# A fused embedding, attention and feed-forward layer: the second normalisation on ScalarE

### What does this kernel compute?

```python
h = concat(patches(x) @ W_embed + b_embed + pos_embed, txt)     # 64 x 273 x 256
# attention
xn = layernorm(h)
q, k, v = xn @ Wq.T, xn @ Wk.T, xn @ Wv.T
y = softmax(q @ k.T) @ v + xn
h = h + y / norm(y)                                             # h_mid in the kernel
# feed-forward
z = layernorm(h)                                                # the second normalisation
h = h + (silu(z @ wg.T) * (z @ wu.T)) @ wd.T
# layernorm(h) = (h - mean) / sqrt(var + 1e-5), over the last axis
```

### Which lines change?

GpSimd makes `-mean * rstd` for the second normalisation also, with a buffer and a semaphore for each of the two normalisations. ScalarE writes `z_norm = h_mid * rstd + (-mean * rstd)` as an activation with a scale and an offset for each row. In ScalarE's list it stands ahead of the two copies of down_T, at the end of each slot; VectorE's instruction goes.

```diff
-            def inverse_std_and_shift(n):
-                pool.wait_ge(mv_done[0], 3 * n + 3)
-                nc.gpsimd.tensor_tensor(neg_mean[:, :], mv[0][:, :, 0], neg_one[0:half_rows, :],
-                                        ALU.mult).then_inc(negated, 1)
-                inverse_std(0, n)
...
+            def inverse_std_and_shift(which, n):
+                pool.wait_ge(mv_done[which], 3 * n + 3)
+                nc.gpsimd.tensor_tensor(neg_mean[which][:, :], mv[which][:, :, 0], neg_one[0:half_rows, :],
+                                        ALU.mult).then_inc(negated[which], 1)
+                inverse_std(which, n)
+                pool.wait_ge(negated[which], n + 1)
+                pool.wait_ge(rstd_done[which], n + 1)
+                if which == 1:
+                    if above_zero(3 * n):
+                        pool.wait_ge(normed[1], 3 * n)
+                nc.gpsimd.tensor_tensor(shift[which][:, :], neg_mean[which][:, :], rstd[which][:, :], ALU.mult
+                                        ).then_inc(shifted[which], 1)
...
             def odd_slot(k, kind):          # GpSimd, and the same in even_slot
...
-                inverse_std(1, n)
+                inverse_std_and_shift(1, n)
...
+            def normalise_z(n, par, t):     # ScalarE
+                r = ROWS[t]
+                if t == 0:
+                    act.wait_ge(shifted[1], n + 1)
+                nc.scalar.activation(z[0:r, t, :], h2[par][0:r, t, :], ACT.Identity, bias=shift[1][0:r, t:t + 1],
+                                     scale=rstd[1][0:r, t:t + 1]).then_inc(normed[1], 1)
...
                 if at.refill:
                     fill_hi(2, at.use("fill2"), at.bank("fill2"))
+                for t in range(T):
+                    normalise_z(n, 1, t)
                 if at.ff:
                     down_out_of_psum(m, 0)
                     down_out_of_psum(m, 1)
...
-            def normalise_z(n, par, t):     # VectorE
-                r = ROWS[t]
-                if t == 0:
-                    dve.wait_ge(rstd_done[1], n + 1)
-                nc.vector.tensor_scalar(z[0:r, t, :], h2[par][0:r, t, :], mv[1][0:r, t, 0:1],
-                                        rstd[1][0:r, t:t + 1], ALU.subtract, ALU.mult).then_inc(normed[1], 1)
...
                 if at.ahead:
                     projection_lo(n + 1, 1)
-                for t in range(T):
-                    normalise_z(n, 1, t)
                 if at.refill:
                     fill_lo(2, at.his("fill2"), at.bank("fill2"))
```

More of the change, by code:

```diff
@@ L202, in fusion_layer @@
         rden = sb("one_over_denominator", [half_rows, T])
-        neg_mean = sb("minus_mean", [half_rows, T])
-        shift = sb("minus_mean_rstd", [half_rows, T])
+        neg_mean = [sb(f"minus_mean{i}", [half_rows, T]) for i in range(2)]
+        shift = [sb(f"minus_mean_rstd{i}", [half_rows, T]) for i in range(2)]
         neg_one = sb("minus_one", [P, T])
@@ L244, in fusion_layer @@
         proj_split = sem("proj_split")
-        negated = sem("negated")
-        shifted = sem("shifted")
+        negated = [sem(f"negated{i}") for i in range(2)]
+        shifted = [sem(f"shifted{i}") for i in range(2)]
         x_hi = sem("x_hi")
@@ L384, in inverse_std @@
                                         ALU.pow).then_inc(rstd_done[which], 1)
-            def inverse_std_and_shift(n):
-                pool.wait_ge(mv_done[0], 3 * n + 3)
-                nc.gpsimd.tensor_tensor(neg_mean[:, :], mv[0][:, :, 0], neg_one[0:half_rows, :],
-                                        ALU.mult).then_inc(negated, 1)
-                inverse_std(0, n)
[L392 to L395, removed]
+            def inverse_std_and_shift(which, n):
[10 more added lines that the diff above has]
+                                        ).then_inc(shifted[which], 1)
             def normalise_x(n, par, t):
                 if t == 0:
-                    pool.wait_ge(shifted, n + 1)
+                    pool.wait_ge(shifted[0], n + 1)
                     pool.sem_inc(pool_passed, 1)
@@ L403, in normalise_x @@
                 nc.gpsimd.tensor_scalar(xn[par][0:r, t, :], h[par][0:r, t, :], rstd[0][0:r, t:t + 1],
-                                        shift[0:r, t:t + 1], ALU.mult, ALU.add).then_inc(normed[0], 1)
+                                        shift[0][0:r, t:t + 1], ALU.mult, ALU.add).then_inc(normed[0], 1)
             def x_lo(n, par, t):
@@ L420, in hid_lo @@
                                         ALU.subtract).then_inc(hid_split, 1)
-            inverse_std_and_shift(0)
+            inverse_std_and_shift(0, 0)
             for t in range(T):
@@ L434, in odd_slot @@
                 if at.ahead:
-                    inverse_std_and_shift(n + 1)
+                    inverse_std_and_shift(0, n + 1)
                     for t in range(T):
@@ L1113, in even_slot @@
                     projection_hi(n + 1, 1)
+                for t in range(T):
+                    normalise_z(n, 0, t)
                 if at.ff:
@@ L1429, in even_slot @@
                     projection_lo(n + 1, 1)
-                for t in range(T):
-                    normalise_z(n, 0, t)
             even_slot(0, FIRST)
```

### What did one profiled run look like?

One profiled execution on the slowest core, in us unless ns is written; L12 is line 12 of the kernel. 1 busy time (PEld: TensorE's weight loads), 2 busy tenths in 40 slices (PEclk: granted clock), 3 DMA queues, 4 the chain that ended last, 5 costly groups with the idle time before them and its releaser, 6 DMA issues.

```text
span 1730.1 us, 42090 instructions
## 1 busy us (share of the span) xinstructions
PE 1644.1 (95%) x12912; PEld 1600.7 (93%) x12912; DVE 1397.9 (81%) x3478; ACT 1036.3 (60%) x2957; POOL 731.8 (42%) x1238
## 2 busy tenths in 40 slices
PE   5689999999999999999999999999999999999997
PEld 4589999999999999999999999999999999999986
DVE  3568889888888888888988888888888888888885
ACT  3356666666566665666665666666666666566653
POOL 0225345434444444444543534543444444444452
PEclk9789999999999999999999999999999999999999
DMA  5101111101111101111110111110111110111000
GB/s 157 31 4 46 43 38 44 43 10 44 43 38 44 44 21 32 44 39 42 44 34 18 44 43 38 44 43 11 44 43 38 44 44 21 31 44 41 12 16 21
DMA packets 31628, 66.05 MB, mean 38 GB/s; under 512 B 2892, under 2 KB 28658, under 8 KB 28914
## 3 DMA queue, kind: packets, MB, share of 16 engines
q1 hardware_dynamic: 31602, 65.72, 14.4%
HBM read 47.81 MB, written 17.89 MB: 38 GB/s over the span
## 4 chain that ended last, share of the span: by engine, by line
PE 73%; DVE 18%; issue 6%; ACT 2%; DMA 1%; POOL 0%; DVEq 0%; POOLq 0%; SPq 0%; ACTq 0%
PE feed_forward L620 14%; PE feed_forward L621 13%; PE attention L501 11%; PE attention L502 11%; PE attention L503 11%; DVE h_mid L1186 8%; PE transposing L555 4%; DVE z_norm L1206 3%; PE transposing L672 3%; PE transposing L595 3%; PE transposing L524 3%; PE transposing L547 2%; ACT tanh L951 2%; DVE hid L1229 1%; DVE patches_T_lo L1141 1%
## 5 line engine op out<-in xcount | busy, mean ns | idle before, releaser
L419 POOL TENSOR_TENSOR hid_T_lo<-hid,hid_T_hi 128x273 fp32r<-128x273 f32 x384 | 277.1, 734 | 272.2 <-ACT hid_T_hi L889 272.1
L1229 DVE TENSOR_TENSOR hid<-gated,feed_forward 128x273 f32<-128x273 f32 x384 | 166.2, 433 | 96.3 <-PE feed_forward L621 80.1
L620 PE MATMUL feed_forward<-z_T_hi,w_up_T_hi 128*128 128x274 f32 x768 | 228.6, 315 | 1.3 <-DVE gated L1220 1.3
L620 PE MATMUL feed_forward<-z_T_hi,w_gate_T_hi 128*128 128x274 f32 x768 | 220.4, 305 | 0.0
L389 POOL TENSOR_TENSOR minus_mean<-mean_var,minus_one 98x3 f32<-98x3 f32 x64 | 12.3, 192 | 475.9 <-DVE mean_var L1199 475.9
L621 PE MATMUL feed_forward<-z_T_lo,w_up_T_hi 128*128 128x274 f32 x768 | 210.4, 291 | 0.0
L621 PE MATMUL feed_forward<-z_T_lo,w_gate_T_hi 128*128 128x274 f32 x768 | 210.0, 290 | 0.0
L620 PE MATMUL feed_forward<-hid_T_hi,w_down_T_hi 128*128 128x274 f32 x768 | 203.6, 297 | 2.7 <-POOL hid_T_lo L419 2.7
L889 ACT ACTIVATE hid_T_hi<-hid 128x273 fp32r<-128x273 f32 x384 | 164.5, 428 | 65.3 <-DVE hid L1229 62.3
L621 PE MATMUL feed_forward<-hid_T_lo,w_down_T_hi 128*128 128x274 f32 x768 | 199.5, 290 | 0.0
L951 ACT ACTIVATE tanh<-feed_forward 128x273 f32<-128x273 f32 x384 | 151.8, 395 | 73.3 <-PE feed_forward L621 68.5
(11 more groups left out here) (123 smaller groups left out, 5260.7 us busy)
## 6 DMA issues: line engine op xcount, KB each, us to landing
raw_pixels<-in_x SPq DMA_DIRECT2D x32, 1176.0 KB
out_h<-result SPq DMA_DIRECT2D x64, 196.0 KB
h<-in_txt SPq DMA_DIRECT2D x64, 77.0 KB
out_h<-result SPq DMA_DIRECT2D x64, 77.0 KB
w_stage<-in_L_tok_W_embed SPq DMA_DIRECT2D x1, 768.0 KB, 10.1
result<-in_L_ffn_w_gate SPq DMA_DIRECT2D x1, 768.0 KB, 9.2
result<-in_L_ffn_w_up SPq DMA_DIRECT2D x1, 768.0 KB, 4.8
result<-in_L_ffn_w_down SPq DMA_DIRECT2D x1, 768.0 KB, 4.7
```

What stands on the lines that cost most here:

```text
L419: nc.gpsimd.tensor_tensor(hidT[1][:, c, 0:tokens], hid[HID(m_par, c)][:, :], hidT[0][:, c, 0:tokens].bitcast(F32), ALU.subtract).then_inc( ...
L620: nc.tensor.matmul(dst, weights[0], right[0], start=start, stop=False)
L1229: nc.vector.tensor_tensor(hid[HID(m_par, c)][:, :], ga[c % 2][:, :], fb[(2 * c + 1) % 3][:, 0:tokens], ALU.mult).then_inc(hid_done, 1)
```

### What were the times without the change?

| what | value |
|---|---|
| time, median of 3 runs | 1730.27 us (1729.52 to 1730.7) |
| the profiled execution: span | 1730.1 us |
| TensorE (PE) busy | 1644.1 us, 95% |
| VectorE (DVE) busy | 1397.9 us, 81% |
| ScalarE (ACT) busy | 1036.3 us, 60% |
| GpSimd (POOL) busy | 731.8 us, 42% |
| z_norm on VectorE | 192 instructions, 130.8 us, mean 734 ns |
| z_T_hi on ScalarE, z_T_lo on VectorE | mean 398 ns and 438 ns |
| down_T (copy out of PSUM) on ScalarE | 128 instructions, mean 398 ns |

### What happened to the run time?

The edit cost 0.84% of the run time.

| | before | after |
|---|---|---|
| time, median of 4 runs | 1729.89 us (1729.12 to 1730.7) | 1744.77 us (1744.32 to 1745.69) |
| ratio to before, 95% interval | | 1.0084 (1.007 to 1.0099) |
| span of the profiled execution | 1730.1 us | 1742.5 us |
| VectorE busy | 1397.9 us | 1275.8 us |
| ScalarE busy | 1036.3 us | 1123.4 us |

What follows compares the result with a forecast made beforehand. TensorE was taken to set the pace, busy 1644.1 of 1730.1 us. Most of the 17.4 us wait would reappear one step later, keeping about 0.1 us a pair, 3 us over 32 pairs: 1727 us, between 1715 and 1739.

Steps and rivals of the forecast that it cites:

- TensorE's wait of 17.4 us for z_norm is about what can be won: TensorE waits 32 times, once in two images, for VectorE's z_norm: 17.4 us in all, about the change's direct gain.
- The offset is ready 1.62 us after GpSimd starts, so ScalarE begins at about 941.5: GpSimd, from minus_mean to the offset's end, needs 1.62 us from 939.88; ScalarE gets the offset at about 941.5.
- Three ScalarE passes of z_norm take about 1.05 us: On ScalarE, two passes took 0.71 us, so three take about 1.05; z_norm ready at about 942.6, the 0.53 us wait gone.
- ScalarE works in order, and two copies out of PSUM and the pixel move stand between z_norm and the split of z_T: ScalarE's copies (0.6 us) and pixel move (0.85 to 0.94) delay the split of z_T to about 944.0 to 944.1.
- About 0.1 us a pair is kept: TensorE's next transposes start at about 944.9 against 944.97; about 0.1 us per image pair is kept, 3 us over 32.
- VectorE's free time buys nothing more: VectorE's freed time gains nothing further, as its other late results hang on tanh and h_mid, which are not moved.
- The strongest way to the other side: 0.5 us for each pass, 1741 us: Per-row scale and offset make each ScalarE pass 0.5 us, not 0.35; split 0.45 us later, 0.35 us a pair lost.

### Why was the prediction wrong?

The kernel takes 1.0084 times as long (1744.77 us against 1729.89 us), where 1727 us and a small gain were forecast. The main cause of the measured outcome is a chain that got longer at a place without slack. Once in two images TensorE depends in turn on what GpSimd makes of the statistics, on z_norm and on the split of z_T. Two added GpSimd instructions put 0.48 us into that chain, and ScalarE gave nothing back. With only the offset added on GpSimd and z_norm left on VectorE the kernel took 1745.44 us, as long as with the whole change; with z_norm on ScalarE and no offset made, it took 1728.87 us, 0.9993 of before (0.9983 to 1.0002). So the move to ScalarE in itself is worth next to nothing either way.

- *TensorE's wait of 17.4 us for z_norm is about what can be won.* Right as a place, but the wait is not a quantity of its own. It was forecast to go; after the change it was still 14.0 us, and 22.0 us appeared one step later, at the transposes of down_T. With the scale and the offset left out of the three passes it did go (1.5 us in all).
- *The offset is ready 1.62 us after GpSimd starts, so ScalarE begins at about 941.5.* Right: z_norm started 1.64 us after it (946.52 less 944.88), which on the clock of the trace before, where GpSimd starts at 939.88, is 941.52. The two extra instructions cost 0.48 us, since without them it started after 1.16 us.
- *Three ScalarE passes of z_norm take about 1.05 us.* This is the step that failed. They took 1.59 us. The price came from plain copies, which have neither a scale nor an offset for each row: x_split_hi lasts 411 ns in the trace, a z_norm pass 588 ns, and the step from one to the next is 0.50 us instead of 0.31. z_norm was ready 3.23 us after GpSimd's start, not 2.72. The 0.54 us over 31 pairs are 16.7 us of the 17.8 us that the forecast was off. With the three passes made plain copies at the same place (1.03 us) the kernel took 1728.36 us, 0.998 of before, which is the ratio that was forecast (1727 to 1730.27 us).

  That it comes out so well is in part luck, as two other terms were off and nearly cancelled. From the start of the split to the transposes of down_T 0.84 us were forecast, and 0.99 us passed (1.01 us before the change). The two copies and the pixel move were put at 1.45 to 1.54 us, and took 1.39 us.

  The Trainium skill (ScalarE: Activation LUTs, What ACT_TABLE_LOAD costs) gives 186 ns plus 0.833 ns for each element with a constant scale and offset, and 93 ns more for each that is read per row; for 256 elements that is an estimate of 399 and 585 ns. The trace agrees: 401 ns for the copies of h_mid, 588 ns with both operands per row.
- *ScalarE works in order, and two copies out of PSUM and the pixel move stand between z_norm and the split of z_T.* Right, and shown twice: with the pixel move put into ScalarE's idle 1.09 us ahead of z_norm the kernel took 1723.87 us, with the copies of down_T put there 1726.99 us, though z_norm itself ended no earlier. This is why ScalarE's shorter writing (1.59 us against 2.29 us on VectorE) gained nothing: without the offset z_norm ended 0.71 us sooner than before, and the split of z_T only 0.02 us.
- *About 0.1 us a pair is kept.* Wrong by the failed step: 0.43 us a pair was lost.
- *VectorE's free time buys nothing more.* No run isolated it. VectorE lost 122 us of busy time, and with z_norm on ScalarE and no offset made, the time was 0.9993 of before, so whatever it bought is too small to be seen.
- *The strongest way to the other side: 0.5 us for each pass, 1741 us.* This is what happened: 0.50 us from pass to pass, and 1744.77 us. The price of the pass was met; the loss was put at 0.35 us a pair and measured 0.43 us. It was given as a possibility only, and the sum went by the plain copy.

### What carries over to other kernels?

When work moves to an engine that has time to spare, add up the chain from the last input to the next user on the slow engine, with everything that stands in the new engine's list between them; a share of 60% busy says nothing on that. Price the moved operation from a row with the same kind of operands, not only the same shape, and count the small helper instructions on a third engine at full length. If the new engine has to wait for its input, put independent work of its list into that wait: here that alone turned 1.0084 into 0.9961.

### What did the runs show that was not expected?

- A wait can keep its size while its cause is mended. With the scale and the offset left out of ScalarE's passes, TensorE's wait for z_T_lo stayed at 22.4 us (22.0 us with the change as made). Of the 15.2 us by which the span fell, 12.5 us came off in the wait for z_norm that precedes it on the same chain (14.0 to 1.5 us).
- Two GpSimd instructions on 98x3 numbers, 0.19 us each, lengthened the kernel by 14.5 us when added alone. They cost 0.48 us a time and not 0.38, as from the end of rstd to the start of the product that needs it 0.14 us passed on the same engine (946.16 to 946.30).
- GpSimd hardly gained when VectorE no longer wrote z_norm beside it: at the end of an odd slot its three x_split_lo took 2.11 us with the change and 2.21 us before. VectorE's z_norm lasted 399 ns at the least and 819 ns in the median in the kernel before, and 108 of its 131 us ran beside them. What makes it twice as long was not isolated.
